# A global-context block on one core: GpSimd's additions with a repeated column, three products of the first sample on GpSimd, short chunks at both ends

**Profile.** The page is one execution under the profiler, slowest core; times in us unless marked ns, Lnnn a source line. Parts: engine busy times, 40 slices in busy tenths (PEclk is TensorE's granted clock), DMA queues, the critical chain, the costliest instruction groups (busy, mean ns, idle before and its releaser), DMA issues.

```text
span 1291.0 us, 8284 instructions
## 1 busy us (share of the span) xinstructions
PE 1005.1 (78%) x2204; PEld 443.3 (34%) x2204; DVE 999.8 (77%) x1747; ACT 580.1 (45%) x785; POOL 646.8 (50%) x198
## 2 busy tenths in 40 slices
PE   9989787878778697786887778777788787878740
PEld 5434333324233343333333333332333333333320
DVE  6989887888679777887868787787777877878660
ACT  2355453535435354453544445444353543545441
POOL 0075653908438092470925619175290752908437
PEclk9989898998989989898988989989799887998875
DMA  9989999999999999999999999999999999999969
GB/s 360 419 328 402 426 425 421 426 421 427 424 427 427 427 426 427 428 422 425 427 426 428 426 427 428 426 427 427 428 426 426 427 426 424 416 425 425 425 277 405
DMA packets 76351, 537.69 MB, mean 416 GB/s; under 512 B 5136, under 2 KB 5392, under 8 KB 15888
## 3 DMA queue, kind: packets, MB, share of 16 engines
q1 hardware_dynamic: 75344, 536.89, 99.3%
q10 hardware_dynamic: 960, 0.26, 0.1%
HBM read 268.70 MB, written 268.44 MB: 416 GB/s over the span
## 4 chain that ended last, share of the span: by engine, by line
DMA 52%; DVE 23%; PE 10%; issue 7%; POOL 6%; ACT 1%; SPq 0%; POOLq 0%; DVEq 0%
DMA xs<-in_x_dram 26%; DMA out_dram<-xs 25%; PE logits L203 8%; DVE products L299 8%; DVE exps L299 6%; DVE logits L290 6%; POOL xs L179 6%; DVE xs L333 3%; PE mapped L214 2%; DVE products L314 0%; POOLq L55 0%; ACT exps L243 0%; ACT xs L255 0%; DVE context L326 0%; SPq L134 0%
## 5 line engine op out<-in xcount | busy, mean ns | idle before, releaser
L203 PE MATMUL logits<-xs,neg_w 128*128 128x512 f32 x2048 | 972.2, 635 | 127.5 <-DMA xs<-in_x_dram 127.5
L179 POOL TENSOR_SCALAR xs<-xs,context 128x1024 f32<-128x1024 f32 x192 | 646.2, 3383 | 635.3 <-DVE context L326 635.3
L203 PEld LDWEIGHTS logits<-xs,neg_w 128*128 128x128 f32 x2048 | 411.0, 204 | 675.9 <-issue 490.5
L243 ACT ACTIVATE exps<-logits,neg_max 128x1024 f32<-128x1024 f32 x256 | 285.0, 1113 | 583.3 <-DVE logits L290 583.3
L290 DVE TENSOR_SCALAR_CACHE_REDUCE logits<-logits,neg_b 128x1024 f32<-128x1024 f32 x256 | 329.7, 1288 | 211.8 <-PE logits L203 211.8
L255 ACT ACTIVATE xs<-xs,context 128x1024 f32<-128x1024 f32 x256 | 285.4, 1137 | 99.1 <-DVE context L326 99.1
L299 DVE SCALAR_TENSOR_TENSOR products<-xs,exps 128x1024 f32<-128x1024 f32 x256 | 318.3, 1243 | 0.6
L299 DVE SCALAR_TENSOR_TENSOR exps<-xs,exps 128x1024 f32<-128x1024 f32 x256 | 313.7, 1226 | 0.0
L214 PE MATMUL mapped<-pooled,w2T 128*128 128x1 f32 x128 | 29.4, 351 | 113.2 <-DVE products L314 113.2
L214 PEld LDWEIGHTS mapped<-pooled,w2T 128*128 128x128 f32 x128 | 28.5, 328 | 126.0 <-issue 126.0
L333 DVE TENSOR_SCALAR xs<-xs,context 128x1024 f32<-128x1024 f32 x64 | 70.0, 1154 | 0.6
(11 more groups left out here) (15 smaller groups left out, 13.4 us busy)
## 6 DMA issues: line engine op xcount, KB each, us to landing
out_dram<-xs SPq DMA_DIRECT2D x126, 2048.0 KB, 27.5
xs<-in_x_dram SPq DMA_DIRECT2D x110, 2048.0 KB, 24.5
xs<-in_x_dram SPq DMA_DIRECT2D x35, 1024.0 KB, 23.0
out_dram<-xs SPq DMA_DIRECT2D x4, 1024.0 KB, 4.8
xs<-in_x_dram SPq DMA_DIRECT2D x2, 512.0 KB, 5.0
xs<-in_L_conv_w_dram ACTq DMA_DIRECT2D x1, 256.0 KB, 10.5
neg_w<-in_L_conv_w_dram ACTq DMA_DIRECT2D x1, 1.0 KB, 4.3
neg_b<-in_L_conv_b_dram ACTq DMA_DIRECT2D x1, 0.5 KB, 6.7
```

Source lines behind the costliest of these rows:

```text
L179: nc.gpsimd.tensor_scalar(resident(n, k, 1), resident(n, k, 1), context[:, n % ROUND, 1:2], None, ALU.add).then_inc(second_half_added, 1)
L203: last = nc.tensor.matmul(logits[:, c % LOGIT_BUFS, b * BANK:(b + 1) * BANK], neg_w1[:, h:h + 1].to_broadcast([P, P]), resident(n, k, h, b ...
L243: nc.scalar.activation(exps[:, c % EXP_BUFS, :], logits[:, c % LOGIT_BUFS, :], ACT.Exp, bias=neg_max[:, n % ROUND, k:k + 1], scale=-1.0, a ...
```

**Starting point.**

- median of three runs: 1291.29 us (1289.82 to 1293.62)
- profiled execution: 1292.81 us, span 1291.0 us
- moved by the DMA queues: 537.69 MB, mean 416 GB/s
- busy: PE, DVE, ACT, POOL: 1005.1, 999.8, 580.1, 646.8 us
- POOL addition (L179), 128x1024, x192: 3383 ns mean
- DVE addition (L333), 128x1024, x64: 1154 ns mean
- ACT addition (L255), 128x1024, x256: 1137 ns mean

**Reference program.**

```python
logits = jnp.einsum('ncs,c->ns', xf, w1) + b1     # xf: (16, 256, 16384)
attn = jax.nn.softmax(logits, axis=-1)
pooled = jnp.einsum('ncs,ns->nc', xf, attn)
ctx = jnp.einsum('oc,nc->no', w2, pooled) + b2
return x + ctx[:, :, None, None]
```

**Patch.**

- The first and the last sample get chunks of 512 positions: the last 1024 positions of both, and the first 1024 of the first sample, are two chunks each.
- In the first sample the second half of chunks 4, 8 and 12 is multiplied by GpSimd, and ScalarE sums the product.
- Additions of the context go by groups of 2048 positions. GpSimd's is a `tensor_tensor` whose second operand is the context column repeated along the row, instead of a `tensor_scalar`, and it starts after VectorE's additions to the first two groups.
- The first group of the first and of the last sample is stored by channel halves, not by chunks of positions.
- Loads of the last sample are issued one store behind and not two. Its last group comes in three pieces.
- ScalarE's additions to the previous sample are spread otherwise; six warm-up matmuls and not twelve.

```diff
-    CHUNKS = H * W // CHUNK
+    PIECE = 1024
     GROUP = 2048
-    PER = GROUP // CHUNK
     GROUPS = H * W // GROUP
     TOTAL = SAMPLES * GROUPS
     SLOTS = 13
     LOGIT_BUFS = 3
     EXP_BUFS = 2
     ROUND = 2
-    LEAD = 4
-    QUEUED = 2
-    URGENT = 4
-    WARM_UPS = 12
+    URGENT = 2
+    WARM_UPS = 6
     DONE = 16
     LAST = SAMPLES - 1
     W2_AT = 10
 
+
+
+    def chunks(n):
+        size = [CHUNK] * (H * W // CHUNK)
+        if n in (0, LAST):
+            size[-1:] = [BANK, BANK]
+        if n == 0:
+            size[:1] = [BANK, BANK]
+        ends = list(itertools.accumulate(size))
+        return [(hi - w, hi) for hi, w in zip(ends, size)]
+
+    def chunks_before(n):
+        return sum(len(chunks(i)) for i in range(n))
+
+    COLUMNS = len(chunks(0))
+
+
+    SHARED = (4, 8, 12)
+
+    def shared(n, i):
+        return n == 0 and i in SHARED
...
     def load_in_pieces(j):
-        return j < PER or j % GROUPS == GROUPS - 1
-
-    def store_in_pieces(j):
+        return j < 2 or j % GROUPS == GROUPS - 1
+
+
+    def store_by_halves(j):
         return j == 0 or j == LAST * GROUPS
+
+    def stores_of(j):
+        return HALVES if store_by_halves(j) else 1
+
+
+    def queued(j):
+        return 1 if j >= LAST * GROUPS else 2
 
     def turn(j):
...
         @block.sync
         def _(sp):
+            def piece(j, lo, hi, landed):
+                n, g = divmod(j, GROUPS)
+                sp.dma_start(xs[:, j % SLOTS, :, lo:hi],
+                             x_v[:, n, :, g * GROUP + lo:g * GROUP + hi]).then_inc(landed, DONE)
+
             def load(j):
-                n, g = divmod(j, GROUPS)
                 s = j % SLOTS
+                if not load_in_pieces(j):
+                    piece(j, 0, GROUP, slot_loaded[s])
+                    return
                 if j == 0:
-                    sp.dma_start(xs[:, s, :, 0:BANK], x_v[:, n, :, 0:BANK]).then_inc(first_bank_loaded, DONE)
-                    sp.dma_start(xs[:, s, :, BANK:CHUNK], x_v[:, n, :, BANK:CHUNK]).then_inc(slot_loaded[s], DONE)
-                elif load_in_pieces(j):
-                    sp.dma_start(xs[:, s, :, 0:CHUNK],
-                                 x_v[:, n, :, g * GROUP:g * GROUP + CHUNK]).then_inc(slot_loaded[s], DONE)
+                    piece(j, 0, BANK, first_bank_loaded)
+                piece(j, BANK if j == 0 else 0, PIECE, slot_loaded[s])
+                piece(j, PIECE, GROUP - BANK if j == TOTAL - 1 else GROUP, second_loaded[s])
+                if j == TOTAL - 1:
+                    piece(j, GROUP - BANK, GROUP, last_bank_loaded)
+
+            def wait_added(n, g, h):
+                if h == 0:
+                    sp.wait_ge(first_half_added, n * GROUPS + g + 1)
+                elif g < URGENT:
+                    sp.wait_ge(urgent_half_added, n * URGENT + g + 1)
                 else:
-                    sp.dma_start(xs[:, s], x_v[:, n, :, g * GROUP:(g + 1) * GROUP]).then_inc(slot_loaded[s], DONE)
-                if load_in_pieces(j):
-                    sp.dma_start(xs[:, s, :, CHUNK:GROUP],
-                                 x_v[:, n, :, g * GROUP + CHUNK:(g + 1) * GROUP]).then_inc(second_loaded[s], DONE)
-
-            def wait_added(n, k):
-                sp.wait_ge(first_half_added, n * CHUNKS + k + 1)
-                if k < URGENT:
-                    sp.wait_ge(urgent_half_added, n * URGENT + k + 1)
-                else:
-                    sp.wait_ge(second_half_added, n * (CHUNKS - URGENT) + k - URGENT + 1)
+                    sp.wait_ge(second_half_added, n * (GROUPS - URGENT) + g - URGENT + 1)
 
             def store(j):
                 n, g = divmod(j, GROUPS)
                 s = j % SLOTS
-                if store_in_pieces(j):
-                    for k in range(PER):
-                        wait_added(n, g * PER + k)
-                        sp.dma_start(out_v[:, n, :, g * GROUP + k * CHUNK:g * GROUP + (k + 1) * CHUNK],
-                                     xs[:, s, :, k * CHUNK:(k + 1) * CHUNK]).then_inc(slot_stored[s], DONE)
-                else:
-                    wait_added(n, g * PER + PER - 1)
-                    sp.dma_start(out_v[:, n, :, g * GROUP:(g + 1) * GROUP], xs[:, s]).then_inc(slot_stored[s], DONE)
+                cols = slice(g * GROUP, (g + 1) * GROUP)
+                if store_by_halves(j):
+                    for h in (1, 0):
+                        wait_added(n, g, h)
+                        sp.dma_start(out_v[:, n, h, cols], xs[:, s, h, :]).then_inc(slot_stored[s], DONE)
+                    return
+                for h in range(HALVES):
+                    wait_added(n, g, h)
+                sp.dma_start(out_v[:, n, :, cols], xs[:, s]).then_inc(slot_stored[s], DONE)
 
             for j in range(SLOTS):
                 if j == SLOTS - 1:
                     sp.wait_ge(w2_transposed, HALVES * HALVES)
                 load(j)
+            following = SLOTS
             for j in range(TOTAL):
                 store(j)
-                if QUEUED <= j < TOTAL - SLOTS + QUEUED:
-                    sp.wait_ge(slot_stored[(j - QUEUED) % SLOTS], stores_signalled(j - QUEUED))
-                    load(j - QUEUED + SLOTS)
+                while following < TOTAL and following - SLOTS + queued(following) <= j:
+                    before = following - SLOTS
+                    sp.wait_ge(slot_stored[before % SLOTS], stores_signalled(before))
+                    load(following)
+                    following += 1
             for j in range(TOTAL - SLOTS, TOTAL):
                 sp.wait_ge(slot_stored[j % SLOTS], stores_signalled(j))
...
+            for i in SHARED:
+                first, end = chunks(0)[i]
+                pool.wait_ge(first_half_pooled, i + 1)
+                nc.gpsimd.tensor_tensor(exps[:, i % EXP_BUFS, 0:end - first], resident(0, first, end, 1),
+                                        exps[:, i % EXP_BUFS, 0:end - first], ALU.mult).then_inc(shared_multiplied, 1)
             for n in range(SAMPLES):
-                pool.wait_ge(context_ready, n + 1)
-                for k in range(URGENT, CHUNKS):
-                    nc.gpsimd.tensor_scalar(resident(n, k, 1), resident(n, k, 1), context[:, n % ROUND, 1:2], None,
+                pool.wait_ge(urgent_half_added, (n + 1) * URGENT)
+                for g in range(URGENT, GROUPS):
+                    nc.gpsimd.tensor_tensor(to_add(n, g, 1), to_add(n, g, 1),
+                                            context[:, n % ROUND, 1:2].to_broadcast([P, GROUP]),
                                             ALU.add).then_inc(second_half_added, 1)
...
+            def wait_loaded(n, at):
+                g, at = divmod(at, GROUP)
+                j = n * GROUPS + g
+                if j == 0 and at < PIECE:
+                    pe.wait_ge(first_bank_loaded if at == 0 else slot_loaded[0], DONE)
+                elif at == 0:
                     pe.wait_ge(slot_loaded[j % SLOTS], DONE * turn(j))
-                elif k % PER == 1 and load_in_pieces(j):
+                elif at == PIECE and load_in_pieces(j):
                     pe.wait_ge(second_loaded[j % SLOTS], DONE * second_pieces(j))
+                elif at == GROUP - BANK and j == TOTAL - 1:
+                    pe.wait_ge(last_bank_loaded, DONE)
+
+            def chunk_logits(n, i):
+                c = chunks_before(n) + i
+                first, end = chunks(n)[i]
                 if c >= LOGIT_BUFS:
                     pe.wait_ge(exp_ready, c + 1 - LOGIT_BUFS)
-                for b in range(CHUNK // BANK):
-                    if c == 0:
-                        pe.wait_ge(first_bank_loaded if b == 0 else slot_loaded[0], DONE)
+                for lo in range(first, end, BANK):
+                    wait_loaded(n, lo)
                     for h in range(HALVES):
-                        last = nc.tensor.matmul(logits[:, c % LOGIT_BUFS, b * BANK:(b + 1) * BANK],
-                                                neg_w1[:, h:h + 1].to_broadcast([P, P]),
-                                                resident(n, k, h, b * BANK, (b + 1) * BANK),
+                        last = nc.tensor.matmul(logits[:, c % LOGIT_BUFS, lo - first:lo - first + BANK],
+                                                neg_w1[:, h:h + 1].to_broadcast([P, P]), resident(n, lo, lo + BANK, h),
                                                 start=(h == 0), stop=(h == HALVES - 1))
                 last.then_inc(logits_ready, 1)
...
-            def chunk_exp(n, k):
-                c = n * CHUNKS + k
+
+
+            def chunk_exp(n, i):
+                c, r = chunks_before(n) + i, n % ROUND
+                first, end = chunks(n)[i]
                 act.wait_ge(min_ready, c + 1)
-                if c >= EXP_BUFS:
-                    act.wait_ge(chunk_pooled, c + 1 - EXP_BUFS)
-                nc.scalar.activation(exps[:, c % EXP_BUFS, :], logits[:, c % LOGIT_BUFS, :], ACT.Exp,
```

(167 more changed lines are left out.)

**Forecast.** The prediction took DMA traffic as the bound, with time lost where the DMA runs dry. The end 3.3 us earlier and the first sample 1.5 to 2 us earlier made about minus 5: 1286 us, between 1281 and 1291.

**Effect.** Run time went up by 0.72%.

The changed kernel takes 1300.89 us (1299.77 to 1304.05, four runs) against 1292.07 us for the kernel before (1289.82 to 1293.62, four runs): a ratio of 1.0072, 95% interval 1.0053 to 1.009. It is slower, and the prediction of 1286 us missed.

The account below looks back on a forecast made before the run.

Parts of the forecast that it names:

- faster additions inside the stream move nothing: Between the kernel's two ends, where the DMA queue moves 426 GB/s: quicker additions there were to change the time by nothing.
- GpSimd must keep up at the end: After the last context: six additions of 2048 columns after VectorE's 4.5 us, each allowed up to 5.4 us.
- The strongest case against: At the end: two-input addition no faster than twice 3383 ns, last one ending about 1243, time 1296 us; no separate chance.
- The end: one load ahead of one store more, 3.3 us earlier: Last sample: last group lands one transfer earlier, minus 4.9 us; extra chunk plus 0.5, larger first addition plus 1.1.
- The first sample: 1.5 to 2 us earlier: First sample: products minus 3.7 us, start minus 1; extra chunks plus 1, waits plus 1, larger first addition plus 1.1.
- Three products of 1.2 us: First sample: three products of 1.23 us leave VectorE, claimed to save 3.7 us.
- The start: Beginning of the first sample: an earlier start, claimed to save 1 us.
- The larger first addition, plus 1.1 us: First store, in first and last sample: waits for an addition of 2048 columns, not 1024, costing 1.1 us more.

**Why the prediction was wrong.**

**The main cause.** VectorE multiplies both halves of x by the exponentials; these products have two inputs in SBUF. The change made GpSimd's additions of the context two-input and 2048 columns long, and while one of them runs, the products wait: one of 1.2 us by itself took up to 4.7 us. The products took 797 us in all (409.6 + 387.5) instead of 632, 11 us in each of the 15 samples whose additions meet them. The second context came at 152.50 us instead of 138.99, the DMA engines stood still for some 6 us around it, from 149 to 155 (3 GB/s from 150 to 155), and the kernel took 1300.89 us against 1292.07. With one-tensor additions of 1024 columns, as the kernel before has them, and everything else as changed, the products took 624 us, the second context came at 140.70, and the kernel took 1288.11 us, against 1292.37 for the kernel before beside it: the addition's form and length cost 12.8 us, and the rest of the change brings 4.3 us. Either the form or the length alone does harm. One-tensor additions of 2048 columns in the changed kernel gave 1298.05 us, and two-input additions of 1024 columns in the kernel before gave 1306.76 us against 1293.30; there VectorE's own additions of the context were lengthened too, from 1154 to 2378 ns.

**That faster additions inside the stream move nothing.** This is the step that failed: the prediction put at nothing what GpSimd's additions do between the two ends of the kernel, and they cost 12.8 us. It took GpSimd's additions by their own length and by where the DMA ran dry before, and left out what they do to VectorE beside them. The trace of before gave a hint that was not followed: GpSimd's addition had a mean of 3383 ns, though its shortest took 2837, so the two engines already met there. Then it was GpSimd that waited; in the changed kernel it is VectorE. The Trainium skill, "SBUF — State Buffer", section "Who interferes with whom", says that a VectorE instruction with two inputs in SBUF contends with a GpSimd instruction that reads SBUF. The traces agree: the products stretched up to 4.7 us, while the minimum, whose input is in PSUM, kept its 1.28 us.

**Why VectorE's idle time did not absorb it.** VectorE was busy for 77% of the span before, and in the middle its idle time did absorb it: from 300 to 1200 us both kernels moved 426 GB/s. But the mean hides the two ends. A context closes a sample: the delay piles up before it, and nothing of the sample can be stored until then. In the second sample of the kernel before, VectorE was busy for all of the 40 us from 90 to 130, so it had nothing to give. From 1200 to 1240 us VectorE was busy all 40 us in the changed kernel (29.8 before), and it, not the loads, set the last context.

**That GpSimd must keep up at the end.** The prediction allowed up to 5.4 us for each addition of 2048 columns after the last context; they took 3.60 us. The strongest case against, an addition no faster than 6.8 us, did not come about, and the time was slower for another reason. The Trainium skill, "GPSIMD Engine Reference", section "Elementwise — side-by-side cycle accounting", has 4497 ns for a two-input addition of 2048 columns; here it took 3598 ns alone and 4574 ns (median) beside VectorE, and the measurement decides. Nor was the speed of any use: with the two-input form in the last sample alone the end came 43.5 us after the last context, with the one-tensor form, 5.43 us each, 43.6.

**The end: one load ahead of one store more, 3.3 us earlier.** In the changed kernel the last context came at 1254.22 us instead of 1247.40. Once the products are not held the direction is right: with the additions in one-tensor pieces of 1024, it came at 1242.07 us, 5.3 us earlier where the prediction's terms give 4.4, and the dry stretch shrank from 11.0 to 2.3 us. Not all of these 8.7 us reached the end: from 1205 to 1220 us that kernel moved 365 GB/s where the one before moved 425, worth 2.1 us, and its first store came 1.0 us later. That its gain of 4.3 us lies near the forecast 5 is partly luck, as the end gave more than forecast and the first sample nothing.

**The first sample: 1.5 to 2 us earlier.** Wrong; the first context came 0.7 us later (73.53 against 72.79). Three products of 1.2 us were taken from VectorE, but TensorE delivered a chunk each 3.46 us and was the next limit, and GpSimd's multiplications held VectorE's next products. With those three products back on VectorE, the first context came at 73.73 us, so they brought 0.2 us instead of 3.7. The start, forecast 1 us earlier, was no longer ahead at the fifth 1024 positions (VectorE's minimum began at 25.11 us against 25.00), again by a wait for TensorE. The sum took VectorE for the only limit.

**The larger first addition, plus 1.1 us.** Mis-sized, with 0.1 us measured. VectorE's addition of 2048 columns took 1284 ns, hardly more than the 1154 ns mean of 1024 columns before, and GpSimd now waits until VectorE's additions are over; before, the two ran side by side, and VectorE's took from 0.74 to 1.61 us. From context to first store it was 1.43 us before (72.79 to 74.22) and 1.56 after (73.53 to 75.09).

**What to carry to other kernels.**

Before GpSimd's work is made denser or its instructions longer, look at what VectorE does at the same time: an instruction that is shorter by itself can lengthen the engine that sets the pace, and the length of one instruction matters as much as its form. Ask who waits for whom now: a mean well above the shortest instance of the same instruction (3383 against 2837 ns) can be a sign that two engines already meet. And before work is taken from an engine, compare the next one's time for the same unit (3.46 against 3.50 us).

**What was not expected of the hardware.**

- GpSimd's one-tensor addition of 1024 columns costs VectorE's products nothing (1215 and 1207 ns), that of 2048 columns holds one by 2.3 us in each chunk that it meets, although it does the same work. In both cases VectorE's 1.2 us minimum lies between two pairs of products, and the shorter addition seems to do its reading there. With 2048 columns VectorE was held to about 3.9 us after the addition's start and let in 1.9 us before its end. Why twice the columns hold the products for so much longer was not settled.
- After the last context, with no VectorE work beside it, GpSimd's two-input addition with a repeated column is the faster one: 1.88 us for 1024 columns and 3.60 for 2048, against 2.84 and 5.44 for the one-tensor form.
- VectorE's addition of one half in place took 0.74 us at its shortest for 1024 columns and 1.28 us for 2048, and 2.38 us (mean, 1024 columns) beside two-input additions of GpSimd.
